# A transformer layer's PSUM banks divided seven to one in place of six to two

### What is the reference?

```python
# attention, per batch: x is (1024, 256) after a layer norm
q = (x @ W_DQ.T) @ W_UQ.T
c_kv = x @ W_DKV.T
k, v = c_kv @ W_UK.T, c_kv @ W_UV.T              # 16 heads of 16
scores = where(causal, q @ k.T / 4, -inf)        # per head
ctx = softmax(scores) @ v
x = x + layernorm(ctx @ W_O.T + b_O)
# FFN
h = fwht(layernorm(x) * SU_ug) / 64
h = silu(h @ W_gate.T * scale) * (h @ W_up.T * scale)
h = fwht(h * SU_dp) / 64
x = x + layernorm(h @ W_down.T * scale)
```

### What was edited?

The constants give seven banks X0 to X6 to the scheduler and one bank V0 to the products of probabilities and values. A quad's first such product then depends on the transpose of the quad just before it, where it had depended on the one two quads earlier. At most `BANKS - 1` banks may be held by "sa", "st" and "gu" together, so six in place of five; the limits of each kind (2, 2, 5) stay. Several due times and the slacks of VectorE and GpSimd are changed with it, and so the order of the instructions.

```diff
-BANKS = 6
+BANKS, COLLECTORS = 7, 1
@@ WINDOWS, SLACK
-    "project": [(-0.463, -0.354), (-0.309, -0.260)],
+    "project": [(-0.463, -0.354), (-0.390, -0.341)],
     "values": [(-0.031, 0.257), (0.031, 0.081)],
-    "maxima": [(-0.407, 0.783), (-0.407, 0.783)],
+    "maxima": [(-0.411, 0.779), (-0.411, 0.779)],
     "scores": [(0.004, 0.274), (0.400, 1.000)],
-    "context": [(0.173, 0.576), (0.677, 1.250)],
-    "ffn": [(0.402, 0.939), (1.052, 1.430)],
+    "context": [(0.054, 0.603), (0.677, 1.250)],
+    "ffn": [(0.397, 0.939), (1.052, 1.430)],
 }
-SLACK = {"PE": 22.0, "ACT": 256.0, "DVE": 33.0, "Pool": 410.0, "SP": 922.0, "FFN": 60000.0}
+SLACK = {"PE": 22.0, "ACT": 256.0, "DVE": 20.0, "Pool": 512.0, "SP": 922.0, "FFN": 60000.0}
@@ AT_ENDS, the due times of the first and the last batch
-    ("context", 0, 0): (0.274, 0.751), ("ffn", 0, 0): (0.280, 1.167), ("project", 0, 0): (0.006, 0.026),
+    ("context", 0, 0): (0.154, 0.833), ("ffn", 0, 0): (0.280, 1.167), ("project", 0, 0): (0.006, 0.026),
-    ("ffn", 0, 1): (1.015, 1.488), ("project", 0, 1): (-0.364, 0.026), ("scores", 0, 1): (0.398, 0.999),
-    ("values", 0, 1): (-0.077, 0.000), ("project", 1, 0): (-0.797, -0.488), ("project", 1, 1): (-0.441, -0.397),
+    ("ffn", 0, 1): (1.015, 1.302), ("project", 0, 1): (-0.364, 0.248), ("scores", 0, 1): (0.398, 1.066),
+    ("values", 0, 1): (-0.077, 0.000), ("project", 1, 0): (-0.797, -0.493), ("project", 1, 1): (-0.441, -0.397),
-    ("ffn", 3, 1): (0.817, 1.380), ("project", 3, 1): (-0.419, -0.399), ("scores", 3, 1): (0.348, 0.948),
-    ("values", 3, 1): (0.216, 0.410),
+    ("ffn", 3, 1): (0.814, 1.377), ("project", 3, 1): (-0.412, -0.392), ("scores", 3, 1): (0.348, 0.948),
+    ("values", 3, 1): (0.189, 0.383),
@@ follows, "pv"
-        n = QUADS * a + rest[2] - 2
+        n = QUADS * a + rest[2] - COLLECTORS
@@ layer
-        for i in range(2):
+        for i in range(COLLECTORS):
             psum[f"V{i}"] = ctx.enter_context(nc.psum_tensor(f"psum_V{i}", [P, CH], F32))
@@ accumulator
-            return f"V{n % 2}", n // 2
+            return f"V{n % COLLECTORS}", n // COLLECTORS
```

### What does the profiler show before the change?

The page is one execution under the profiler, slowest core; times in us unless marked ns, Lnnn a source line. Parts: engine busy times, 40 slices in busy tenths (PEclk is TensorE's granted clock), DMA queues, the critical chain, the costliest instruction groups (busy, mean ns, idle before and its releaser), DMA issues.

```text
span 923.4 us, 13756 instructions
## 1 busy us (share of the span) xinstructions
PE 892.0 (97%) x4856; PEld 451.7 (49%) x4856; DVE 646.8 (70%) x1488; ACT 466.8 (51%) x923; POOL 231.1 (25%) x379
## 2 busy tenths in 40 slices
PE   5999999999999999999999999999999999999996
PEld 3444444445554654446544474445544465334745
DVE  4469997688867767687798685667887666662431
ACT  2345655564555165555664427564664537656221
POOL 3634332101332132232242122210231122111302
PEclk9999999999999999999999999999999999999998
DMA  8995214011210002672134101340220001000000
GB/s 239 326 277 182 59 52 138 18 35 55 63 35 1 1 25 73 196 232 77 33 101 149 35 13 35 105 136 2 65 86 2 2 1 47 1 2 1 12 11 23
DMA packets 72698, 68.05 MB, mean 74 GB/s; under 512 B 9011, under 2 KB 72115, under 8 KB 72627
## 3 DMA queue, kind: packets, MB, share of 16 engines
q1 hardware_dynamic: 72086, 66.65, 23.4%
q10 hardware_dynamic: 544, 0.52, 0.2%
HBM read 37.40 MB, written 29.36 MB: 72 GB/s over the span
## 4 chain that ended last, share of the span: by engine, by line
PE 89%; DVE 4%; ACT 2%; issue 2%; DMA 1%; SPq 1%; POOL 1%; POOLq 0%; DVEq 0%; ACTq 0%
PE psum_X L1413 24%; PE psum_V L1380 14%; PE psum_X L1330 13%; PE psum_X L1360 12%; PE psum_X L1427 12%; PE psum_X L1393 3%; PE psum_X L1285 3%; DVE row_max L1097 2%; PE psum_X L1336 2%; PE psum_X L1253 2%; ACT probs L1021 1%; DMA wug<-w_up_t 1%; PE psum_X L1301 1%; PE psum_X L1263 1%; PE psum_X L1288 1%
## 5 line engine op out<-in xcount | busy, mean ns | idle before, releaser
L1021 ACT ACTIVATE probs<-psum_X 128x512 f32<-128x512 f32 (+1 forms) x608 | 315.7, 576 | 207.7 <-PE psum_X L1360 197.8
L1413 PE MATMUL psum_X<-late,wug 128*128 128x512 f32 x512 | 249.4, 597 | 2.1 <-ACT late L1035 1.2
L1330 PE MATMUL psum_X<-k_stack,q_stack 96*128 96x512 bf16 (+3 forms) x768 | 208.4, 327 | 2.2 <-ACT probs L1021 1.2
L1360 PE MATMUL psum_X<-q_stack,k_stack 99*128 99x512 bf16 (+3 forms) x768 | 202.5, 326 | 1.6 <-ACT probs L1021 0.8
L1097 DVE TENSOR_REDUCE row_max<-psum_X 128x1 f32<-128x512 f32 (+3 forms) x224 | 137.6, 661 | 31.7 <-PE psum_X L1336 28.0
L927 POOL TENSOR_SCALAR_AFFINE_SELECT probs<-probs 128x512 f32<-128x512 f32 x128 | 83.2, 654 | 278.8 <-ACT probs L1021 278.6
L1100 DVE TENSOR_REDUCE row_max<-psum_X 128x1 f32<-128x512 f32 x192 | 125.4, 681 | 36.9 <-PE psum_X L1330 36.4
L1380 PE MATMUL psum_V<-probs,v_ones 128*32 128x512 f32 (+3 forms) x1536 | 143.8, 492 | 2.4 <-POOL probs L927 1.1
L1103 DVE CUSTOM_DVE_ANT_0 psum_X<-psum_X,mask 128x384 f32<-128x384 f32 (+1 forms) x192 | 116.0, 645 | 31.9 <-PE psum_X L1330 31.0
L1413 PEld LDWEIGHTS psum_X<-late,wug 128*128 128x128 f32 x512 | 92.6, 190 | 71.2 <-issue 54.3
L1427 PE MATMUL psum_X<-wd,hT 128*128 128x256 f32 x512 | 126.2, 380 | 0.9 <-DVE hT L1219 0.9
(11 more groups left out here) (92 smaller groups left out, 668.5 us busy)
## 6 DMA issues: line engine op xcount, KB each, us to landing
k_stack<-k_scratch SPq DMA_DIRECT2D x30, 384.0 KB, 4.4
q_stack<-q_scratch SPq DMA_DIRECT2D x24, 384.0 KB, 4.7
q_scratch<-parts SPq DMA_DIRECT2D x16, 384.0 KB, 3.1
k_scratch<-parts SPq DMA_DIRECT2D x16, 384.0 KB, 3.0
xr<-x SPq DMA_DIRECT2D x8, 512.0 KB, 3.8
q_scratch<-parts SPq DMA_DIRECT2D x16, 256.0 KB, 3.1
k_scratch<-parts SPq DMA_DIRECT2D x16, 256.0 KB, 3.2
out<-xr SPq DMA_DIRECT2D x16, 256.0 KB, 2.1
```

Source lines behind the costliest of these rows:

```text
L1021: nc.scalar.activation(probs[:, slot, h:h + heads, columns], scores, ACT.Exp, scale=DH ** -0.5)\
L1330: last = nc.tensor.matmul(dst[:, keys * i:keys * (i + 1)], q_stack[0:KS, a, head + i, P * qt - CH * a:P * (qt + 1) - CH * a], k_stack[0:KS ...
L1360: last = nc.tensor.matmul(dst[:, width * i:width * (i + 1)], k_stack[0:KM, head + i, P * kt:P * (kt + 1)], q_stack[0:KM, a, head + i, colu ...
L1413: last = nc.tensor.matmul(psum[bank][:], wug[:, c, j0:j0 + P], x2T[:, c, :], start=(c == 0), stop=(c == DT - 1))
```

### What were the times without the change?

| | before |
|---|---|
| median of 3 runs | 927.23 us (925.04 to 927.34) |
| the profiled execution's own time | 925.15 us |
| its span in the profile | 923.4 us |
| TensorE busy (PE) | 892.0 us, 97% |
| VectorE (DVE), ScalarE (ACT), GpSimd (POOL) busy | 646.8, 466.8, 231.1 us |
| share of PE in the chain that ended last | 89% |
| mean granted TensorE clock | 0.997 |

### What happened to the run time?

Run time stayed within half a per cent, down by 0.36%.

| | before | after |
|---|---|---|
| median of 6 runs each, side by side | 926.29 us (925.04 to 927.34) | 922.83 us (921.71 to 923.87) |
| ratio, 95% interval | | 0.9964 (0.9953 to 0.9976) |
| span of the profiled execution | 923.4 us | 920.0 us |
| TensorE busy | 892.0 us | 887.9 us |
| span less TensorE busy | 31.4 us | 32.1 us |

What follows compares the result with a forecast made beforehand. TensorE was taken to bound the kernel, busy 892.04 us of 923.40. The sum was 927.2 - 2.0 (bank waits) - 1.3 (other idle time) + 0.5 (single collector) = 924.4 us, with a range of 914 to 935.

Steps and rivals of the forecast that it cites:

- TensorE bounds the middle of the kernel: In the 840 us between the two ends, TensorE sets the time and has only about 10.4 us idle.
- Bank waits are 2.6 us in all, 2.0 of them to be saved: TensorE waits for banks given back by exponentials: 1.2 row-maximum scores, 0.8 transposed scores, 0.6 first FFN product; 2.0 us saved.
- A sixth of the other 7.8 us of idle time: Other TensorE idle time in the middle: 1.3 us saved, as its order is laid out anew with one more bank.
- The single collector leaves 0.5 us uncovered: At 31 handovers the next quad's first product awaits a 0.72 us transpose; other TensorE work covers all but 0.5 of 22 us.
- The strongest way to the other side: A third of the handovers cost the transpose plus one queued VectorE instruction, 10 x 1.4 = 14 us, less 3.3: 938 us.

### Why was the prediction right in its total, and wrong in most of its terms?

The main cause of the gain (926.29 to 922.83 us by the medians, 3.4 us between the profiled spans): TensorE lost 6.1 us less behind banks that came back late, 10.1 in place of 16.2 us counted from start to start of its steps, because with seven banks in place of six it seldom has to wait until an exponential has read its scores (3.4 in place of 10.0 us); waits behind row maxima grew from 4.2 to 6.1 us. 2.8 us of the gain came back as other waits. With the changed order kept and one bank taken away again the kernel took 945.35 us and the bank waits were 29.7 us. With the old order kept and one collector, a seventh bank brought them from 16.4 to 7.2 us. The bank gives the time only together with an order laid out for it: with seven banks, one collector and the old due times the kernel took 928.92 us, 0.27% more than before, and with the new due times on six banks and two collectors 939.29 us.

- *TensorE bounds the middle of the kernel.* Right: it was busy 97% of both spans, and what TensorE lost from start to start accounts for the spans, from 76.8 us in 920.0 (the changed kernel) to 98.4 in 941.7 (its order with one bank less).
- *Bank waits are 2.6 us in all, 2.0 of them to be saved.* This is the term that was mis-sized. The forecast read the waits of matmul rows, and their records run on past the moment at which the next product could start (those of 384 columns are 0.34 us long and start 0.17 us apart when nothing holds them), so a wait of some 0.2 us leaves almost no gap. Loads of weights, which wait ahead of the product, showed 25.9 us behind exponentials for the two score stages. Counted from start to start, bank waits were 16.2 us, and 6.1 of them went.
- *A sixth of the other 7.8 us of idle time goes as well, 1.3 us.* Wrong in sign, and the sixth had no row behind it. Waits for data grew by 1.6 us, of which products waiting for masked probabilities make 1.3, and losses with no late releaser grew by 1.2. The idle time that the profile shows rose from 31.4 to 32.1 us; only the busy time fell, by 4.1.
- *The single collector leaves 0.5 us uncovered.* In the changed kernel nothing: each of the 31 first products of a quad comes at least 0.49 us after the transpose that it needs, and none was released by it. The reason given, that TensorE has other work meanwhile, holds only as far as the order puts that work there. With the old order kept and one collector the kernel took 935.41 us: five first products waited, 8.5 us of load waits together, and TensorE's granted clock fell to 0.50 for 10.2 us around the two longest; a run of this kernel that was granted 0.998 of the clock took 931.08 us. With the order laid out anew but six banks, the kernel took 933.59 us and the price moved into bank waits, 23.1 in place of 16.2 us.
- *The strongest way to the other side, a third of the handovers exposed, 938 us.* It did not occur in the changed kernel. Its kind was real: with the old order kept, five exposed handovers lost 7.8 us, 1.6 each on average where 1.4 had been reckoned, and the kernel took 935.41 us. The clock's share, up to 5.1 us, was not in the forecast.

So the forecast of -2.8 us met the measured -3.4 us (of the spans) by luck, as its terms erred in opposite directions: +4.1 us more saved at banks, 4.1 us less at the other waits (2.8 lost where 1.3 were to be won), 0.5 us less at the collector, and 0.14 us from an earlier start. What stays open is why one collector costs bank waits when the order is laid out for it. Exponentials then wait longer for a slot that products free (11.0 us in 10 cases behind products with six banks, one collector and the old due times, 8.8 us in 8 before), but in the changed kernel, with few bank waits, they did so for 11.7 us in 12 cases, so this alone doesn't explain it. It also stays open why the new due times suit seven banks and one collector and not six and two.

### What carries over to other kernels?

On an engine that is busy 97% of the span, look for the gain in the spacing of starts and in the waits of the weight loads, not in the idle time of the matmul rows. Before taking a second buffer away, look up in the trace how often its two uses overlap: here 5 of 31 did, but with a fixed order those five lost 7.8 us of TensorE time, and up to 5.1 us more by the clock. A buffer count and the order that was tuned for the old count are one setting; either half alone was slower here, by 3.2 to 13 us beside the kernel before on the same chip.

### What did the runs show of the hardware?

A long wait of TensorE can cost twice. With one collector and the old order TensorE's granted clock went from 1.00 to 0.50 1.2 us behind the end of a 2.27 us wait of its weight loads, and again during one of 2.67 us, and stayed there for 3.4 and 6.8 us. The length of one wait does not settle it: the kernel before kept 1.00 through a gap of 2.4 us in its products at 21.7 us, and with seven banks, one collector and the old due times the clock fell to 0.50 at 697.9 us with no gap over 1.0 us in the 8 us ahead. The Trainium skill (TensorE: Matmul & The Clock Gate, "What's actually happening") gives two states of the clock, 1.2 and 2.4 GHz; the profiled executions here agree, with 0.50 and 1.00 alone.

A step that waited for a bank started 0.055 us (median) after the end of the instruction that gave it back in the kernel before, and 0.057 in the one after; one that waited for data started no less than 0.14 us after it in nine cases of ten.
